# A decoder layer's expert stage: rows scattered by slot, or gathered by token number

## The chip, the cores and the metric

One core of one Trainium2 chip. The metric is device time in microseconds (us) of one execution of the whole program; lower is better. Engines as the profile names them: PE is TensorE, PEld its weight loads, DVE VectorE, ACT ScalarE, POOL GpSimd, SP SyncE; a q behind an engine's name is its sequencer.

## The reference

A decoder layer over 8 sequences of 256 tokens, width 256, in float32: a gate computed from x, two attention blocks with layer norms, and an expert layer. The change lies nearly all in the expert layer (T = 2048 tokens, 4 groups of 2 experts, hidden width 512); x5 below is its input, and the norms and residuals around it (x4 among them) belong to the same stage.

```python
gp = softmax(xt @ w_group + b_group)             # 4 groups
g_idx, g_prob = argmax(gp), max(gp)
ep = softmax(einsum('td,gde->tge', xt, w_expert) + b_expert)
ep_sel = ep[g_idx]
e_idx_local, e_prob = argmax(ep_sel), max(ep_sel)
flat_e = g_idx * 2 + e_idx_local                 # one expert of 8 for each token
combine = one_hot(flat_e, 8) * (g_prob * e_prob)
h = relu(einsum('td,edf->etf', xt, w1) + b1)     # 256 -> 512
y = einsum('etf,efd->etd', h, w2) + b2           # 512 -> 256
out = einsum('te,etd->td', combine, y)
```

The layer computes only the chosen expert of each token. After it come, for each token, z = x5 + gate * y, a layer norm, u = that + x4, and a second layer norm, whose result is the output.

## The kernel before, in words

The program is three stages, one after the other, each closed by a barrier of all engines: `gate_stage` (0 to 87 us of the profile), `attention_stage` (89 to 739), `moe_stage` (740 to 924), which is called the expert stage here. Each engine has its own instruction stream, and semaphores order them; SP issues most loads.

Gate stage. TensorE transposes x (L315) and makes the products of queries and keys, one load of 256 KB for each sequence into one of two buffers. GpSimd issues, near its start, a write of 5.9 MB of blanks to `xs_d` (L290 to L298). SP also loads here what the attention stage needs first, `chunk` among it.

Attention stage. An order written out by hand walks through the pairs of sequences. At its start SP queues `w1` (L828) behind the first loads, and VectorE rounds `chunk` (L1281). SP stores each finished sequence's x4 (L813) and x5 (L820) to DRAM, as 128 partitions of two tokens' rows, 2 KB together.

Expert stage. `TILES` = 23 tiles of 128 rows: tokens sorted by expert, each expert's list padded up to full tiles.
- Router. VectorE (L1675 to L1762) turns the logits into a group, an expert and a gate for each token, with exponents from ScalarE (L1638, L1640), counts from two products on TensorE, and ranks by scans; `slot` (L1748) is the place of each token in the sorted list, `texp_i` the expert of each tile, `sel` the matrix that picks a tile's bias row.
- Biases. ScalarE (L1636) and GpSimd (L1557) split b1 and b2 into two rounded parts, `bs`.
- Rows. SP loads x5 and x4 of all tokens into `xr` (16 loads); gate and token number stand in the same rows. GpSimd sends each of 16 groups of 128 rows to `xs_d` by slot (indirect DMA, L1563). When all have landed, SP reads `xs_d` back tile by tile into `XB` = 6 buffers (L1541) and the token numbers into `ids` (L1543).
- Loop over tiles, with c counted in each engine's stream. TensorE: transposes of x (L1604) for tile c+2, bias product (L1610) and two products with `w1` (L133) for c+1, bias product (L1619) and four products with `w2` for c-1, transposes of `hb` for c (L1629). The expert's number is read into a register (L1520) and picks the weights. ScalarE: xT out of PSUM (L1647), `hb` with relu (L1652), hT (L1657), o (L1663). VectorE: z (L1768), statistics (L1773, L1794), aggregates (L1777, L1798), centring (L1782), variances, u (L1789), mr (L1806), two tiles interleaved. GpSimd: two powers (L1570, L1574) and the scatter of o to the output by token number (L1580).

A wait for tile c's event is written `done(engine, semaphore, c)`; it falls away for negative c. The lines that read an expert's number are

```python
        def expert(eng, c):
            return eng.value_load(texp_i[0:1, c:c + 1], min_val=0, max_val=E - 1)
```

## Time and profile before

| What | us |
|---|---|
| median of 3 runs | 931.59 |
| the three runs | 926.28, 931.59, 934.66 |
| the profiled execution | 925.8 |
| its span | 923.9 |

In that span TensorE is busy 695.4 us (75%), VectorE 470.2 (51%), ScalarE 261.7 (28%) and GpSimd 182.5 (20%); the mean granted clock of TensorE is 0.847 of 2.4 GHz. The three stages have different limits, so these shares are means over them. In a line of the timeline the first number is the start in us from the span's start, the second the duration, "out<-in" names the tiles, and the bracket gives the engine's idle time before it and what ended that. Instructions of one kind that follow one another closely are one line, with their count.

### The profile page before, as it was taken

Reading aid. Unit: us, or ns where it says so; the run is one execution under the profiler, and the core shown is the slowest. Engines: PE = TensorE matmul, PEld = TensorE weight load, DVE = VectorE, ACT = ScalarE, POOL = GpSimd, SP = SyncE. Lnnn points to the kernel's source line nnn. Section 1 sums busy time; section 2 is a strip of 40 time slices with the busy share of each in tenths; the row PEclk is TensorE's granted clock in tenths of the full one; section 3 lists DMA queues with packets and bytes.
Section 4 is the critical chain, followed back from the end, with each engine's and each line's share of the span. In section 5 each row is a group of like instructions: output and inputs, shape, how many; then the busy total and the mean of one; then the engine's idle time right before and its main releaser. Section 6 shows DMA issues by size and latency. Waiting matters only on the chain. (4 is left out here: it accounts for less than half of the span.)

```text
span 923.9 us, 11767 instructions
## 1 busy us (share of the span) xinstructions
PE 695.4 (75%) x4012; PEld 443.1 (48%) x4012; DVE 470.2 (51%) x1248; ACT 261.7 (28%) x397; POOL 182.5 (20%) x211
## 2 busy tenths in 40 slices
PE   3961577979888797887887978879786700999993
PEld 3750444555555454555545555545453400565652
DVE  1884354555646456475474655745555270144443
ACT  1110122404244140433422314324042200234342
POOL 1001602102021010202112202011010015034445
PEclk9995778879898797989979799988796755899997
DMA  9590623052321214422305043210422088212210
GB/s 268 165 297 26 223 61 69 2 115 37 73 54 48 69 30 88 77 53 41 81 30 115 2 80 77 53 35 3 80 45 50 12 275 305 55 58 76 74 56 14
DMA packets 66014, 77.87 MB, mean 84 GB/s; under 512 B 10758, under 2 KB 53459, under 8 KB 65832
## 3 DMA queue, kind: packets, MB, share of 16 engines
q1 hardware_dynamic: 51576, 54.17, 23.5%
q10 hardware_dynamic: 10512, 10.62, 5.3%
q0 software_dynamic: 3872, 12.37, 4.2%
q8 instruction: 32, 0.52, 0.3%
q14 instruction: 22, 0.18, 0.1%
HBM read 32.76 MB, written 19.57 MB: 57 GB/s over the span
## 5 line engine op out<-in xcount | busy, mean ns | idle before, releaser
L1342 DVE TENSOR_REDUCE a_nmax<-wide 128x4 f32<-128x1024 f32 x128 | 151.5, 1216 | 75.0 <-PE wide L974 74.4
L1192 ACT ACTIVATE a_E<-wide 128x1024 f32<-128x1024 f32 x128 | 123.4, 1016 | 24.5 <-PE wide L974 24.1
L856 POOL TENSOR_TENSOR a_rstd<-a_var,nhalf 128x2 f32<-128x2 f32 x40 | 27.9, 698 | 513.9 <-DVE a_var L1307 513.9
L133 PE MATMUL bank<-a_th,dw 128*128 128x256 f32 x320 | 107.4, 482 | 10.1 <-DVE a_x L1317 6.6
L974 PE MATMUL wide<-a_K,a_Q 48*128 48x256 f32 x512 | 76.5, 400 | 32.7 <-DMA a_Q<-a_stage 21.5
L1165 ACT ACTIVATE a_th<-bank 128x512 f32<-128x512 f32 x48 | 28.7, 597 | 207.7 <-PE bank L921 207.7
L133 PE MATMUL bank<-dw,a_th 128*128 128x256 f32 x320 | 87.1, 406 | 0.0
L133 PEld LDWEIGHTS bank<-a_th,dw 128*128 128x128 f32 x320 | 69.3, 233 | 35.7 <-issue 15.2
L974 PEld LDWEIGHTS wide<-a_K,a_Q 48*128 48x128 f32 x512 | 49.8, 247 | 73.9 <-issue 46.4
L974 PE MATMUL wide<-a_Q,a_K 50*128 50x256 f32 x512 | 62.9, 337 | 19.6 <-ACT a_E L1192 10.8
L133 PEld LDWEIGHTS bank<-dw,a_th 128*128 128x128 f32 x320 | 62.4, 205 | 27.4 <-ACT a_th L1165 10.1
L963 PE MATMUL bank<-a_E,a_va 128*32 128x256 f32 x1024 | 73.5, 408 | 0.0
L974 PEld LDWEIGHTS wide<-a_Q,a_K 50*128 50x128 f32 x512 | 39.3, 196 | 52.1 <-ACT a_E L1192 24.5
L1293 DVE TENSOR_TENSOR a_stage<-bank,a_stage 128x256 fp32r<-128x256 f32 x64 | 24.0, 416 | 76.6 <-ACT a_stage L1173 76.6
L1768 DVE SCALAR_TENSOR_TENSOR m_z<-wide,m_xs 128x256 f32<-128x256 f32 x23 | 11.1, 484 | 95.1 <-PE wide L133 95.1
L1364 DVE COPY a_cu<-bank 128x256 f32<-128x256 f32 x64 | 26.9, 421 | 42.4 <-PE bank L963 42.4
L133 PE MATMUL bank<-w,m_xT 128*128 x92 | 47.4, 639 | 0.0
L133 PE MATMUL wide<-m_w,m_hT 128*128 x184 | 45.9, 392 | 0.9 <-ACT m_hT L1657 0.9
L1203 ACT ACTIVATE a_mrow<-bank 8x256 fp32r<-8x256 f32 x32 | 11.9, 373 | 115.7 <-PE bank L1025 114.3
L963 PEld LDWEIGHTS bank<-a_E,a_va 128*32 128x32 f32 x1024 | 27.8, 113 | 25.3 <-issue 8.8
L1300 DVE BATCH_NORM_STATS2 a_bn<-bank 128x6 f32<-128x256 f32 x48 | 18.3, 423 | 36.8 <-PE bank L133 36.0
L133 PEld LDWEIGHTS wide<-m_w,m_hT 128*128 128x128 f32 x184 | 33.1, 189 | 7.5 <-issue 1.3
(256 smaller groups left out, 977.8 us busy)
## 6 DMA issues: line engine op xcount, KB each, us to landing
a_K<-a_stage SPq DMA_DIRECT2D x64, 128.0 KB, 3.5
a_Q<-a_stage SPq DMA_DIRECT2D x64, 128.0 KB, 5.3
xs_d<-g_blank POOLq DMA_DIRECT2D x1, 5911.0 KB, 28.5
m_xs<-xs_d SPq DMA_DIRECT2D x23, 257.0 KB, 2.7
w<-in_w_dram SPq DMA_DIRECT2D x1, 4096.0 KB
a_K<-a_stage ACTq DMA_DIRECT2D x32, 128.0 KB, 3.0
a_Q<-a_stage ACTq DMA_DIRECT2D x32, 128.0 KB, 4.8
x_d<-a_x SPq DMA_DIRECT2D x16, 256.0 KB, 4.8
```

What stands on the lines that cost most here:

```text
L133: last = pe.matmul(out, left[c], right[c], start=(start and c == 0), stop=(stop and c == n - 1))
L856: pool.tensor_tensor(rstd[l][:, :], var[l][:, :], nhalf[:, 0:T], ALU.pow).then_inc(rs_ok[l].s, 1)
L963: last = pe.matmul(bank[32 * h:32 * h + 32, 0:S], va[l][:, kt, HC * (h // 2) + 2 * g + h % 2, :], Ex[g % 2][:, kt, h, :], start=(kt == 0), ...
L974: last = pe.matmul(pW[r % 2][:, c * 512 + e * S:c * 512 + (e + 1) * S], left[l][part_, s, tok(t)], right[l][part_, s, :], start=True, stop ...
L1165: act.activation(halves(dst[l]), pT[l][:, :], ACT.Copy).then_inc(done[l].s, 1)
L1192: act.activation(Ex[g % 2][:, kt, :, :], pW[r % 2][:, :].rearrange("p (h s) -> p h s", h=4), ACT.Exp, scale=HD ** -0.5).then_inc(ex.s, 1)
L1203: act.activation(mrow[:, h, 0, :], pT[l][0:HC, h * S:(h + 1) * S], ACT.Copy).then_inc(mx_hi[l].s, 1)
L1293: last = dve.tensor_tensor(stage[l][:, x_, c, 1, :], bank[l][:, c * S:(c + 1) * S], stage[l][:, x_, c, 0, :].bitcast(F32), SU)
L1300: last = dve.bn_stats(bn[l][:, t, :], y(t))
L1342: dve.tensor_reduce(nmax[l][:, t, :].rearrange("p (h c q e) -> p h q c e", h=HALVES, c=C, q=2)[:, jj // 2, jj % 2, :, :], pW[r % 2][:, :]. ...
L1364: dve.tensor_copy(cu[:, g, :], (pT, pD)[g % 2][l][:, 0:S]).then_inc(cu_ok[l].s, 1)
L1768: dve.scalar_tensor_tensor(z[c % 2][:, :], pY[c % 2][:, 0:D], xs[c % XB][:, GATE:GATE + 1], xs[c % XB][:, 0:D], MM, AD).then_inc(z_ok, 1)
```

## The change

- Gate stage: the write of blanks is gone. The rounding of `chunk` moves from the attention stage's start to the gate stage's end.
- Attention stage: x5 and x4 are stored into one array `xc_d`, a row of 2 KB for each token (x5 in its first half, x4 in its second), in runs of 1 KB. The table `b2` (8 rows of 256, spread to all partitions, 1 MB) is loaded behind `w1`.
- Expert stage, rows: the `xr` loads, the scatters and the read back are gone. VectorE builds from the ranks two sets of operands, `want` (for each token and tile: token number, gate, and one for the tile that it lies in) and `place` (its place in the tile); TensorE multiplies them in 16 products that add up to a list of token numbers, gates and used places, 128 x 69. VectorE makes from it `ids` (to read by), `oids` (to write by; out of range for unused places) and `gates`. GpSimd then fetches each tile's rows from `xc_d` by an indirect DMA: eight tiles before its loop, and tile c+8 at the head of turn c, into eleven buffers. A fetch waits until u of the tile 11 before is done.
- Expert stage, biases: `b1` (2 MB, spread) is loaded ahead of `w2`. Both bias products leave TensorE; VectorE adds `b1` in taking the hidden tile out of PSUM (`inner`) and `b2` in taking y out (`first_a`), each with a row of the table picked by a register. Relu moves into ScalarE's hT pass, and ScalarE's hb pass goes. z reads y from SBUF.
- VectorE's loop has a new order, listed at the end of the diff.

```diff
-            sp.dma_start(ahead["chunk"][:, :], I["chunk"]).then_inc(ahead_in, 16)
+            sp.dma_start(chunk[:, :], I["chunk"]).then_inc(chunk_in, 16)
...
-            pool.memset(blank[:, 0:2 * D + 1], 0.0).then_inc(zero_ok, 1)
-            pool.memset(blank[:, 2 * D + 1:ROW].bitcast(I32), B * S).then_inc(zero_ok, 1)
-            pool.wait_ge(zero_ok, 2)
-            pool.dma_start(xs_d.rearrange("(p n) d -> p n d", p=P),
-                           blank[:, :].unsqueeze(1).to_broadcast([P, TILES, ROW])).then_inc(zero_out, 16)
...
+            dve.wait_ge(chunk_in, 16)
+            dve.tensor_copy(ahead["chunk_r"][:, :], chunk[:, :])
...
-                    sp.dma_start(x4_d[2 * i + l:2 * i + l + 1, :, :].rearrange("b p n -> p (b n)"), halves(x1[l])
-                                 ).then_inc(x4_w[l].s, 16)
+                    sp.dma_start(xc_d[(2 * i + l) * S:(2 * i + l + 1) * S, D:ROW].rearrange("(t p) d -> p t d", p=P),
+                                 x1[l][:, :, :]).then_inc(x4_w[l].s, 16)
...
-                    sp.dma_start(x5_d[2 * i + l:2 * i + l + 1, :, :].rearrange("b p n -> p (b n)"), halves(x2[l])
-                                 ).then_inc(x5_w[l].s, 16)
+                    sp.dma_start(xc_d[(2 * i + l) * S:(2 * i + l + 1) * S, 0:D].rearrange("(t p) d -> p t d", p=P),
+                                 x2[l][:, :, :]).then_inc(x5_w[l].s, 16)
...
+            sp.dma_start(b2[:, :, :], I["b2"].partition_broadcast(P)).then_inc(w1_in, 16)
...
-            step(dve.tensor_copy(chunk_r[:, :], chunk[:, :]))
...
-XB, UB = 6, 4
-GATE, TOKEN = 2 * D, 2 * D + 1
...
+XB, UB = 11, 4
+AHEAD = 8
...
-            sp.dma_start(bias[:, 0:F], I["b1"]).then_inc(b_in, 16)
-            sp.dma_start(bias[:, F:], I["b2"]).then_inc(b_in, 16)
             sp.dma_start(cst[:, :], I["cst"].partition_broadcast(P)).then_inc(cst_in, 16)
-            for b in range(B):
-                sp.dma_start(xr[:, b * T:(b + 1) * T, 0:D], x5_d[b].rearrange("p (t d) -> p t d", t=T)).then_inc(x5_in, 16)
-            for b in range(B):
-                sp.dma_start(xr[:, b * T:(b + 1) * T, D:2 * D], x4_d[b].rearrange("p (t d) -> p t d", t=T)
-                             ).then_inc(x4_in, 16)
+            sp.dma_start(b1[:, :, :], I["b1"].partition_broadcast(P)).then_inc(b_in, 16)
             sp.dma_start(w2[:, :, :, :], I["w2"].rearrange("e (c p) f -> p e c f", p=P)).then_inc(w_in, 16)
-            sp.wait_ge(b_lo, 1)
-            sp.dma_start(bs[E:2 * E, :].bitcast(F32), bl[:, :].bitcast(F32)).then_inc(bl_in, 16)
-            sp.wait_ge(xs_w, 16 * NT)
-            for c in range(TILES):
-                done(sp, u_ok, c - XB)
-                sp.dma_start(xs[c % XB][:, :], xs_d[c * P:(c + 1) * P, :]).then_inc(xs_in[c % XB], 16)
-                if c == XB - 1:
-                    sp.dma_start(ids[:, :, :], xs_d.rearrange("(t p) d -> p t d", p=P)[:, :, GATE:TOKEN + 1].bitcast(I32)
-                                 ).then_inc(ids_in, 16)
...
-            pool.wait_ge(b_hi, 1)
-            pool.tensor_tensor(bl[:, :], bias[:, :], bs[0:E, :].bitcast(F32), SU).then_inc(b_lo, 1)
-            pool.wait_ge(x5_in, 16 * B)
-            pool.wait_ge(x4_in, 16 * B)
-            pool.wait_ge(id_ok, 2)
-            pool.wait_ge(slot_ok, 1)
-            for n in range(NT):
-                pool.indirect_dma_start(out=xs_d, out_offset=bass.IndirectOffsetOnAxis(ap=slot[:, n:n + 1], axis=0),
-                                        in_=xr[:, n, :], in_offset=None).then_inc(xs_w, 16)
+
+            def gather(c):
+                done(pool, u_ok, c - XB)
+                pool.indirect_dma_start(out=xs[c % XB][:, :], out_offset=None, in_=xc_d,
+                                        in_offset=bass.IndirectOffsetOnAxis(ap=ids[:, c:c + 1], axis=0)
+                                        ).then_inc(xs_in[c % XB], 16)
+
+            pool.wait_ge(id_ok, 1)
+            for c in range(AHEAD):
+                gather(c)
             flat_out = out.rearrange("b s d -> (b s) d")
             for c in range(TILES + 4):
+                if there(c + AHEAD):
+                    gather(c + AHEAD)
...
-                                                ap=ids[:, c - 3, 1:2], axis=0),
+                                                ap=oids[:, c - 3:c - 2], axis=0),
...
+            pe.matmul(bank[5][:, 0:P], ones[:, :], low[:, :], start=True, stop=True).then_inc(line_mm, 1)
             pe.wait_ge(oh_ok, 1)
             flat = oh[:, :, :].rearrange("p n e -> p (n e)")
             pe.matmul(bank[6][:, 0:NT * E], low[:, :], flat, start=True, stop=True)
             pe.matmul(bank[7][:, 0:NT * E], ones[:, :], flat, start=True, stop=True).then_inc(cnt_mm, 1)
+            pe.wait_ge(want_ok, 3)
+            for n in range(NT):
+                if n % 4 == 0:
+                    pe.wait_ge(place_ok, n // 4 + 1)
+                last = pe.matmul(bank[0][:, 0:3 * TILES], place[:, n, :], want[:, n, :, :].rearrange("p k c -> p (k c)"),
+                                 start=(n == 0), stop=(n == NT - 1))
+            last.then_inc(id_mm, 1)
             pe.wait_ge(tab_ok, 1)
-            pe.wait_ge(sel_ok, 1)
-            pe.wait_ge(bl_in, 16)
-            pe.wait_ge(w_in, 16)
+            pe.wait_ge(oid_ok, 1)
...
-                    pe.matmul(pH[l][:, :], sel[:, c + 1, :], bs[:, 0:F], start=True, stop=False)
...
-                    done(pe, z_ok, c - 3)
-                    pe.matmul(pY[l][:, 0:D], sel[:, c - 1, :], bs[:, F:], start=True, stop=False)
+                    done(pe, y_ok, c - 3)
                     done(pe, hT_ok, c - 1)
+                    if c == 1:
+                        pe.wait_ge(w_in, 16)
...
-            act.wait_ge(b_in, 32)
-            act.activation(bs[0:E, :], bias[:, :], ACT.Copy).then_inc(b_hi, 1)
...
-                if there(c + 1):
-                    l = (c + 1) % 2
-                    done(act, h_mm, c + 1)
-                    done(act, h_tr, c - 1)
-                    act.activation(hb[l][:, :], pH[l][:, :], ACT.Relu).then_inc(hb_ok, 1)
                 if there(c):
                     l = c % 2
                     done(act, h_tr, c)
                     done(act, y_mm, c - 2)
-                    act.activation(halves(hT[l]), pHT[l][:, :], ACT.Copy).then_inc(hT_ok, 1)
+                    act.activation(halves(hT[l]), pHT[l][:, :], ACT.Relu).then_inc(hT_ok, 1)
...
-            dve.tensor_tensor(xr[:, :, GATE:GATE + 1].rearrange("p n o -> p (n o)"), r16[3][:, :], r16[5][:, :], MM
-                              ).then_inc(id_ok, 1)
+            step(dve.tensor_tensor(gate[:, :], r16[3][:, :], r16[5][:, :], MM))
...
-            dve.tensor_copy(xr[:, :, TOKEN:TOKEN + 1].rearrange("p n o -> p (n o)").bitcast(I32), token[:, :]
-                            ).then_inc(id_ok, 1)
+            dve.memset(past[:, :, TILES:TILES + 1], 0.0)
+            dve.wait_ge(line_mm, 1)
+            step(dve.tensor_scalar(line[:, :], bank[5][:, 0:P], -float(P), None, AD))
...
-            dve.tensor_copy(slot[:, :], r16[0][:, :]).then_inc(slot_ok, 1)
+            over = past[:, :, 0:TILES]
+            step(dve.tensor_scalar(r16[1][:, :], r16[0][:, :], 1.0 / P, None, MM))
+            step(dve.tensor_tensor(over, r16[1][:, :].unsqueeze(2).to_broadcast([P, NT, TILES]),
+                                   cst[:, NT:].unsqueeze(1).to_broadcast([P, NT, TILES]), ALU.is_ge))
+            step(dve.tensor_reduce(r16[2][:, :], over, AX.X, AD))
+            step(dve.scalar_tensor_tensor(r16[4][:, :], r16[2][:, :], -float(P), r16[0][:, :], MM, AD))
+            dve.tensor_tensor(want[:, :, 2, :], over, past[:, :, 1:], SU).then_inc(want_ok, 1)
+            dve.wait_ge(want_ok, 1)
+            for k, what in enumerate((token, gate)):
+                dve.tensor_tensor(want[:, :, k, :], want[:, :, 2, :], what[:, :].unsqueeze(2).to_broadcast([P, NT, TILES]), MM
+                                  ).then_inc(want_ok, 1)
+            for n in range(0, NT, 4):
+                dve.tensor_tensor(place[:, n:n + 4, :], line[:, :].unsqueeze(1).to_broadcast([P, 4, P]),
+                                  r16[4][:, n:n + 4].unsqueeze(2).to_broadcast([P, 4, P]), ALU.is_equal).then_inc(place_ok, 1)
             step(dve.tensor_tensor(cmp_t[:, :, :], cst[:, NT:].unsqueeze(2).to_broadcast([P, TILES, E]),
                                    ends[:, :].unsqueeze(1).to_broadcast([P, TILES, E]), ALU.is_ge))
             step(dve.tensor_reduce(texp[:, :], cmp_t[:, :, :], AX.X, AD))
             step(dve.tensor_scalar(texp[:, :], texp[:, :], float(E - 1), None, ALU.min))
             dve.tensor_copy(texp_i[:, :], texp[:, :]).then_inc(tab_ok, 1)
             dve.wait_ge(tab_ok, 1)
...
+            dve.wait_ge(id_mm, 1)
+            dve.tensor_copy(ids[:, :], bank[0][:, 0:TILES]).then_inc(id_ok, 1)
+            step(dve.tensor_scalar(free[:, :], bank[0][:, 2 * TILES:3 * TILES], -float(B * S), float(B * S), MM, AD))
+            step(dve.tensor_copy(gates[:, :], bank[0][:, TILES:2 * TILES]))
+            dve.tensor_tensor(oids[:, :], free[:, :], bank[0][:, 0:TILES], AD).then_inc(oid_ok, 1)
+            dve.wait_ge(b_in, 16)
             dve.wait_ge(c_in, 16)
+            def inner(c):
+                e = expert(dve, c)
+                done(dve, h_mm, c)
+                done(dve, h_tr, c - 2)
+                dve.tensor_tensor(hb[c % 2][:, :], pH[c % 2][:, :], b1[:, bass.ds(e, 1), :].rearrange("p o f -> p (o f)"), AD
+                                  ).then_inc(hb_ok, 1)
+
+            def first_a(c):
+                e = expert(dve, c)
+                done(dve, y_mm, c)
+                done(dve, z_ok, c - 2)
+                dve.tensor_tensor(y[c % 2][:, :], pY[c % 2][:, 0:D], b2[:, bass.ds(e, 1), :].rearrange("p o f -> p (o f)"), AD
+                                  ).then_inc(y_ok, 1)
+
             def first_b(c):
-                done(dve, y_mm, c)
+                done(dve, y_ok, c)
                 done(dve, c_ok, c - 2)
-                dve.scalar_tensor_tensor(z[c % 2][:, :], pY[c % 2][:, 0:D], xs[c % XB][:, GATE:GATE + 1], xs[c % XB][:, 0:D],
+                dve.scalar_tensor_tensor(z[c % 2][:, :], y[c % 2][:, :], gates[:, c:c + 1], xs[c % XB][:, 0:D],
...
+            for c in range(-1, TILES + 3):
+                if there(c + 1):
+                    inner(c + 1)
+                if there(c - 2):
+                    second_a(c - 2)
+                    second_b(c - 2)
+                if there(c - 3):
+                    shift(c - 3)
+                if there(c - 1):
+                    first_a(c - 1)
+                if there(c - 2):
+                    second_c(c - 2)
+                if there(c - 1):
+                    first_b(c - 1)
+                if there(c - 2):
+                    second_d(c - 2)
+                if there(c - 1):
+                    first_c(c - 1)
+                    first_d(c - 1)
+                    first_e(c - 1)
```

## Rows read from the trace of the kernel before

**Rows 1.** Timeline of TensorE, gate stage (start and duration in us; in brackets idle, releaser).
```profile
23.14 0.66 PE L315 MATMUL wide<-ident,g_x 128*128 128x128 f32 x4 [4.52 <-DMA g_x<-in_x_dram]
```

**Rows 2.** DMA issues from 0 to 60 us (KB each, median us to landing).
```profile
xs_d<-g_blank POOLq DMA_DIRECT2D x1, 5911.0 KB, 28.5
...
g_x<-in_x_dram SPq DMA_DIRECT2D x8, 256.0 KB, 4.2
```

**Rows 3.** Timeline, start of the attention stage.
```profile
91.18 0.92 DVE L1281 CAST a_chunk_r<-chunk 4x512 fp32r<-4x512 f32 x1 [4.95 <-issue]
...
120.03 1.23 PE L974 MATMUL wide<-a_K,a_Q 48*128 48x256 f32 x8 [7.24 <-DMA a_Q<-a_stage]
```

**Rows 4.** Timeline, expert stage up to the first tile.
```profile
744.13 1.79 POOL L1557 TENSOR_TENSOR m_bl<-m_bias,m_bs 8x768 fp32r<-8x768 f32 x1 [3.04 <-ACT m_bs L1636]
744.22 0.22 DVE L1681 TENSOR_REDUCE m_r<-m_gx 128x16 f32<-128x64 f32 x1 [2.80 <-ACT m_gx L1638]
...
744.76 1.24 DVE L1683 TENSOR_TENSOR m_gp<-m_gx,m_r 128x64 f32<-128x64 f32 x1
...
758.70 0.29 DVE L1747 TENSOR_REDUCE m_r<-m_rank 128x16 f32<-128x128 f32 x1
...
760.08 1.07 POOL L1563 DMA_INDIRECT xs_d<-m_xr,m_slot  x1 [14.16 <-DVE m_slot L1748]
...
779.20 0.96 POOL L1563 DMA_INDIRECT xs_d<-m_xr,m_slot  x1 [0.30 <-issue]
782.29 2.72 SPq L1541 DMA_DIRECT2D m_xs<-xs_d  x6
...
785.14 1.36 PE L1604 MATMUL bank<-ident,m_xs 128*128 128x128 f32 x4 [32.60 <-DMA m_xs<-xs_d]
```

**Rows 5.** Busy us by engine, 840:860 (PE, PEld, DVE, ACT, POOL; clock, DMA share, GB/s).
```profile
840.00:860.00 20.00, 20.00 (x78) 11.97 (x76) 9.28 (x40) 7.92 (x16) 8.36 (x12) 1.00 0.26 75
```

**Rows 6.** Timeline of TensorE, one turn of the expert loop.
```profile
844.28 1.99 PE L133 MATMUL wide<-m_w,m_hT 128*128 x8
...
846.86 0.49 PE L1610 MATMUL bank<-m_bs,m_sel 16*128 16x512 f32 x1
847.27 1.98 PE L133 MATMUL bank<-w,m_xT 128*128 x4
849.19 0.38 PE L1619 MATMUL wide<-m_bs,m_sel 16*128 16x256 f32 x1
849.50 1.99 PE L133 MATMUL wide<-m_w,m_hT 128*128 x8
```

**Rows 7.** Busy tenths of the DMA engines, 90 to 121 us in 40 slices.
```profile
DMA  4989998999999999999997100000000099998000
```

**Rows 8.** Timeline of VectorE, one operation of 512 columns.
```profile
25.29 0.68 DVE L437 TENSOR_TENSOR g_xl<-wide,g_xh 128x512 fp32r<-128x512 f32 x1
```

**Rows 9.** Timeline of TensorE, narrow products at the attention stage's end.
```profile
736.89 1.65 PE L133 MATMUL bank<-wr,a_tx 128*128 128x12 f32 x8 [0.69 <-ACT a_tx L1165]
```

**Rows 10.** DMA issues from 730 us to the end.
```profile
m_w<-in_w_dram SPq DMA_DIRECT2D x1, 4096.0 KB, 24.5
...
xs_d<-m_xr,m_slot POOLq DMA_INDIRECT x16, 5.7
```

**Rows 11.** Timeline around the first and the last sum of the loop.
```profile
799.40 0.48 DVE L1768 SCALAR_TENSOR_TENSOR m_z<-wide,m_xs 128x256 f32<-128x256 f32 x1 [35.06 <-PE wide L133]
...
909.92 0.48 DVE L1768 SCALAR_TENSOR_TENSOR m_z<-wide,m_xs 128x256 f32<-128x256 f32 x1 [0.88 <-PE wide L133]
910.12 1.03 POOL L1580 DMA_INDIRECT out_dram<-m_o,m_ids  x1 [0.19 <-issue]
910.32 0.48 DVE L1789 SCALAR_TENSOR_TENSOR m_u<-m_z,m_rstd,m_xs 128x256 f32<-128x256 f32 x1
```

**Rows 12.** Instructions of L1520, 844.5:845.4 (ns min/median/max, first and last start).
```profile
L1520 PEldq TENSOR_LOAD <-m_texp_i x1: 309/309/309, 844.7 to 844.7; - x1
...
L1520 PEldq SEQ_ASSERT  x1: 18/18/18, 845.3 to 845.3; - x1
```

More of the change, by code:

```diff
@@ L39 @@
 TILES = NT + E - 1
-ROW = 2 * D + 2
+ROW = 2 * D
 QUADS = H // 4
@@ L159, in __call__, with gate_stage @@
         self.eng.wait_ge(self.sem, self.i * self.per + self.base + self.n)
-def gate_stage(nc, I, sem, ident, nhalf, stat, xsum, chan, wtok, dw, ahead, pT, pD, pS, vT_d, xs_d):
+def gate_stage(nc, I, sem, ident, nhalf, stat, xsum, chan, wtok, dw, ahead, pT, pD, pS, vT_d):
     with ExitStack() as ctx:
@@ L617, in opened, with attention_stage @@
             eng.sem_inc(e.s, 1)
-def attention_stage(nc, I, sem, ident, nhalf, chan, wtok, logit, dw, w1, ahead, pT, pD, pW,
-                    vT_d, x4_d, x5_d):
+def attention_stage(nc, I, sem, ident, nhalf, chan, wtok, logit, dw, w1, b2, ahead, pT, pD, pW,
+                    vT_d, xc_d):
     with ExitStack() as ctx:
@@ L627, in both @@
             return [sb(f"{name}{l}", shape, dt) for l in range(2)]
-        cin, x, pos, rows, brow, bfeat, chunk, part, wr = (
-            ahead[n] for n in "cin x pos rows brow bfeat chunk part wr".split())
-        chunk_r = sb("chunk_r", [2 * C, C * S], F32R)
+        cin, x, pos, rows, brow, bfeat, chunk_r, part, wr = (
+            ahead[n] for n in "cin x pos rows brow bfeat chunk_r part wr".split())
         bsplit = sb("bsplit", [2 * C, 3, P], F32R)
@@ L1458, in moe_stage @@
         w2 = sb("w2", [P, E, FC, D])
-        bias = sb("bias", [E, F + D])
-        bs, bl = sb("bs", [2 * E, F + D], F32R), sb("bl", [E, F + D], F32R)
-        which = some(3, "which", [2 * E, 1])
-        at16 = sb("at16", [2 * E, 2 * E])
-        sel = sb("sel", [2 * E, TILES, P], F32R)
-        xr = sb("xr", [P, NT, ROW])
+        b1 = sb("b1", [P, E, F])
+        past = sb("past", [P, NT, TILES + 1])
+        want = sb("want", [P, NT, 3, TILES])
+        place = sb("place", [P, NT, P])
+        line = sb("line", [P, P])
+        gate = sb("gate", [P, NT])
+        gates = sb("gates", [P, TILES])
+        free = sb("free", [P, TILES])
         gain = sb("gain", [P, D])
@@ L1494, in one @@
             return sem("m_" + name)
-        w_in, b_in, x5_in, x4_in, c_in, m0, masks, cst_in, bl_in, ids_in = (
-            one(n) for n in "w_in b_in x5_in x4_in c_in m0 masks cst_in bl_in ids_in".split())
-        g_in, g_ex, e_in, e_ex, oh_ok, cnt_mm, slot_ok, tab_ok, id_ok, rch = (
-            one(n) for n in "g_in g_ex e_in e_ex oh_ok cnt_mm slot_ok tab_ok id_ok rch".split())
-        b_hi, b_lo, sel_ok, xs_w = (one(n) for n in "b_hi b_lo sel_ok xs_w".split())
+        w_in, b_in, c_in, m0, masks, cst_in = (one(n) for n in "w_in b_in c_in m0 masks cst_in".split())
+        g_in, g_ex, e_in, e_ex, oh_ok, cnt_mm, line_mm, want_ok, place_ok, id_mm, id_ok, oid_ok, tab_ok, rch = (
+            one(n) for n in "g_in g_ex e_in e_ex oh_ok cnt_mm line_mm want_ok place_ok id_mm id_ok oid_ok tab_ok rch".split())
         xs_in = [one(f"xs_in{b}") for b in range(XB)]
@@ L1505, in moe_stage @@
             one(n) for n in "x_tr h_mm h_tr y_mm xT_ok hb_ok hT_ok o_ok rs1_ok rs2_ok".split())
-        z_ok, s1_ok, a1_ok, c_ok, var1_ok, u_ok, s2_ok, a2_ok, var2_ok, mr_ok = (
-            one(n) for n in "z_ok s1_ok a1_ok c_ok var1_ok u_ok s2_ok a2_ok var2_ok mr_ok".split())
+        y_ok, z_ok, s1_ok, a1_ok, c_ok, var1_ok, u_ok, s2_ok, a2_ok, var2_ok, mr_ok = (
+            one(n) for n in "y_ok z_ok s1_ok a1_ok c_ok var1_ok u_ok s2_ok a2_ok var2_ok mr_ok".split())
         pX, pH, pHT, pY = bank[0:2], bank[2:4], bank[4:6], bank[6:8]
@@ L1807, in shift @@
                                          ).then_inc(mr_ok, 1)
-            for c in range(TILES + 2):
-                now, old, older = there(c), there(c - 1), there(c - 2)
-                if now:
-                    first_b(c)
-                if old:
-                    second_a(c - 1)
-                if now:
-                    first_c(c)
-                if old:
-                    second_b(c - 1)
-                if now:
-                    first_d(c)
-                if old:
-                    second_c(c - 1)
-                if older:
-                    shift(c - 2)
-                if now:
-                    first_e(c)
-                if old:
-                    second_d(c - 1)
+            for c in range(-1, TILES + 3):
[18 more added lines that the diff above has]
+                    first_e(c - 1)
 def layouts(inputs):
```

52 lines of the change are left out of this document (21 added, 31 removed).

## The prediction

> **What bounds the kernel now.** I read the stages first, since the change touches all three. The program runs gate stage, attention stage, expert stage, each closed by a barrier, so a saving in one moves the end by its full amount only if it lies on that stage's own chain. I then read the rows of the instructions that the diff removes or moves, for what ended the idle time before them.
>
> In the gate stage TensorE stands 4.52 us for a load of x [rows 1]; such a load, 256 KB, needs 4.2 us in the median, and a 5911 KB write of zeros takes 28.5 us of the same DMA engines [rows 2]. In the attention stage nothing touched is waited for: the first scores wait for a Q transfer at 120.03 [rows 3]. The expert stage has two parts. Up to 785.14 it is a chain: routing numbers on VectorE, 16 scatters on GpSimd's queue, then the read back, while TensorE stands 32.60 us [rows 4]. After that it is a loop over 23 tiles in which TensorE is busy 20.00 of 20.00 us at granted clock 1.00 (2.4 GHz), VectorE 9.28, GpSimd 8.36 [rows 5]. So TensorE bounds the loop, at 849.50 - 844.28 = 5.22 us per tile [rows 6].
>
> **The gate stage.** The zero write goes. Its 28.5 us shared the DMA engines with the loads, and the code prefetches x one turn ahead, so I let the whole 4.52 us go. What ends next there is VectorE, which is late by the same wait, so it all moves. At the stage's end a cast of 4x512 is added; it comes from the attention stage, where it took 0.92 us beside GpSimd work [rows 3]. Nothing hides it now. By its width it could be a third to all of that; I take 0.5. Net -4.0 (bounds -3.5 to -5.5, the latter if other loads were late too).
>
> **The attention stage.** The cast that leaves covered nothing: VectorE was ahead of its next use. The table b2, 1 MB spread over the partitions, queues on SP behind w1. The DMA engines are done with w1 and the K rows in slice 22 of 40 of the 31 us from 90, near 107 us [rows 7]; 1 MB at the pace of the zero write [rows 2] needs 5 us and puts K near 112, and the Q transfer that is waited for begins in slice 33, at 114.8. Cost 0; if that cover were gone, up to 5 us. The x4 and x5 writes become runs of 1 KB in place of 2 KB, as the x loads are already; 0 (up to +0.5 after the last one).
>
> **Up to the first tile.** Removed: ScalarE's and GpSimd's splitting of the bias. VectorE waited 2.80 us for exponents that stood behind it on ScalarE, and a 128x64 product took 1.24 us while GpSimd split the low part, where a reduction of 128x128 takes 0.29 [rows 4]. That is -2.8 and -1.0: the rank sums, ready at 758.99, come at 755.2. The constants load is now first in SP's queue, so it is no new wait.
> Added on VectorE before TensorE can begin: two operations of 16 columns (0.2 each), five of 368 (a row of 512 takes 0.68 [rows 8]; by width 0.49, I take 0.55), one group of 512 (0.68): 3.8 us, so 759.0. The other three groups run beside TensorE. TensorE then makes 16 products with new weights, each in two passes. The four products of 12 columns at 736.89 count as eight passes too, 1.65 us together, 0.206 each [rows 9]; 32 of these, if 69 columns cost what 12 do since weights come new with each, are 6.6 us: 765.6. At half that, were the clock twice as high, 762.3 is the bound below.
> Then a VectorE copy and its signal (0.4), GpSimd's start (from the end of the rank sums to the first scatter 1.09, of it 0.2 the cast of the slots: 0.9 [rows 4]), 766.9. From issue to landing: 5.7 us for the scatters, beside the load of w2 [rows 10]; 3.1 for the last of them, issued at 779.20 and read back from 782.29 on, SP's own start of some 0.2 included [rows 4]. I take 2.9, since w2 should be in: 769.8 against 785.14, -15.3. Bounds -12.5 (landing in 5.7) and -18.6 (the products at half).
> Each later gather follows 1.27 us behind, as the scatters did (760.08 to 779.20 in 15 steps); 8 of them end before the first pow is asked of GpSimd, so the loop never waits for a row. What is queued behind them on GpSimd is that pow, needed 14 us later.
>
> **From the first tile to its sum.** 785.14 to 799.40, 14.3 us [rows 4, 11]. Three H biases and one Y bias go (0.41 and 0.31 at the high clock [rows 6], more at the low): -1.7. The second tile comes 1.27 us behind the first, where six loads came together before, and VectorE's y addition is new: +0.7. Net -1.0.
>
> **The loop.** TensorE loses 847.27 - 846.86 = 0.41 and 849.50 - 849.19 = 0.31: 4.50 us per tile. ScalarE loses the hb pass, and relu moves into its hT pass; it was no bound, so this only makes room. VectorE gains an addition of 512 (0.68) and one of 256 (0.42, between half of that and the 0.48 of a sum [rows 11]): from 9.28 x 5.22 / 20 = 2.42 to 3.5 us. The new order also strings z, statistics, aggregate and z again behind one another where two tiles were interleaved; each link costs what overlapped before, some 0.3 in all: 3.8.
> 22 distances from the first sum to the last, 799.40 to 909.92, 110.5 us now [rows 11], become 20 x 4.7 and 2 x 3.6 (no 512 addition and no load of it at the end): 101.2, -9.3. The tail behind the last sum, 14 us of pow, scatter and ScalarE, is the same code; 0.
>
> **Sum.** 4.0 + 15.3 + 1.0 + 9.3 = 29.6 from the profiled execution's 925.8 (span 923.9 and 1.9 around it): 896.2. The median of the runs shown is 931.6, 5.8 above the profiled one; I keep that distance: 902.
>
> **A rule that speaks against it.** Two operands in SBUF: such a product on VectorE took 1.24 us beside a GpSimd instruction [rows 4], yet the u sum at 910.32, which has them too, takes 0.48 inside the issue of an indirect DMA of 1.03, as long as the z sum before it with one operand in PSUM [rows 11]. The change turns z into such an instruction, since y now comes from SBUF and not from PSUM. The Trainium skill, page "SBUF — State Buffer", section "Who interferes with whom", says that a VectorE instruction with two SBUF inputs contends with a GpSimd instruction that reads SBUF, through a port pair that one of them holds for its whole instruction. By that rule z would meet GpSimd's pow and its indirect DMAs; the trace agrees for the product of [rows 4] and shows it nowhere in the loop.
>
> **Rivals.**
> TensorE stays the bound (loads covered): 20 x 4.50 + 2 x 3.6 = 97.2, 4 us less than forecast: 898. For it: the loads cost TensorE nothing. Against: TensorE has long products to hide them, VectorE hasn't.
> Loads bare: period 5.7, 20 x 5.7 + 2 x 4.1 = 122.2, loop +11.7: 923. Halfway, 5.2, 912.
> Transfers late: b1 (2 MB) stands before w2 (4 MB) in SP's queue; w2 alone took 24.5 us beside the scatters [rows 10], and 6 MB at that pace land at 778 if they start at 741, just before the second product asks for it near 780. If the spread table is read at half pace they land near 790: +9, 911.
> Slower than before: GpSimd becomes the bound, held by VectorE's operations on two SBUF operands. If each of its four instructions per tile is held 1.0 us, as the product was (1.24 against 0.29), it needs 3.6 + 4.0 = 7.6 per tile: 22 x 7.6 = 167, +56.7, less the 20.3 before the loop: 968 with the distance of the median. It decides against the change from 110.5 + 20.3 = 131 us, 5.95 per tile. Against it: the u sum beside the indirect DMA in [rows 11].
> The change doing nothing (numbers late by as much as the scatters saved) would need 15 us in 16 products; the bounds above exclude most of it.
>
> **How the numbers follow.** Forecast (VectorE at 4.5 to 5.0) 0.52; TensorE the bound 0.20; loads bare, 5.0 to 5.7, 0.16; transfers late 0.05; GpSimd held 0.04; the rest 0.03. Only the last sixth of the bare case falls within 1% (about what a measurement here can tell), most of GpSimd's beyond: faster 0.92, same 0.04, slower 0.04. Low end: TensorE's bound with the gains of gate and first tile at their ends, 898 - 1.5 - 3.3, and 5.3 us, by which the fastest run shown lies below the median: 888. High: period 5.5 (20 x 5.5 + 2 x 4.1 - 110.5 = +7.7 on the loop) with a first tile at its lower bound (-12.5) and the rest as above: 922, of which I take 920.
>
> **What the next profile would show.** No wait for x at 23 us, and the stage's end 4 us earlier. First transposes near 766 in place of 785 (4 us of it from the gate). TensorE idle before each group of hb transposes, waiting for VectorE's addition, and VectorE with a gap of about 0.4 before each addition; starts of the sums 4.7 apart. If VectorE waits for TensorE instead, the period is 4.5. I am wrong if sums stand over 5.2 apart, if the pow waits behind a gather, or if the products of the list take over 10 us.

## The result and the profile after

The changed kernel took 893.68 us (median of 4 runs, 887.84 to 894.61) against 931.97 for the kernel before (4 runs): a ratio of 0.958, 95% interval 0.952 to 0.964. The forecast was 902, range 888 to 920. Timed again later on another set of runs, the same kernel had 895.49 (4 runs) against 929.63 (11 runs), ratio 0.963, interval 0.957 to 0.969.

The profiled execution took 894.61, its span is 892.8; that of before was 925.8 and 923.9. By stages, from the first rows of each in the two traces:

| Part | predicted | measured | before, after |
|---|---|---|---|
| gate stage, to the first GpSimd sum of the next | -4.0 | -5.0 | 89.34, 84.33 |
| attention stage, to the router's first reduction | 0 | +2.4 | 651.1, 653.4 |
| from there to the first transposes | -15.3 | -14.7 | 44.7, 30.1 |
| first transposes to first sum | -1.0 | -0.6 | 14.26, 13.69 |
| first sum to last sum | -9.3 | -13.3 | 110.52, 97.19 |
| last sum to the end | 0 | +0.1 | 14.0, 14.1 |
| sum | -29.6 | -31.1 | 923.9, 892.8 |

The timeline of the changed kernel has these rows where [rows 1, 3, 4, 11] stood. L306 are the transposes of the gate stage, L1725 the last of the rank sums, L1577 the router's list, L1535 the fetch, L1589 the transposes of a tile, L1771 its sum z.

```profile
18.76 0.60 PE L306 MATMUL wide<-ident,g_x 128*128 128x128 f32 x4
...
81.05 0.41 DVE L545 CAST chunk_r<-g_chunk 4x512 fp32r<-4x512 f32 x1
84.33 1.27 POOL L864 TENSOR_TENSOR cin<-cin,pos 128x512 f32<-128x512 f32 x1 [13.34 <-SPq L817]
...
114.65 1.22 PE L967 MATMUL wide<-a_K,a_Q 48*128 48x256 f32 x8 [7.16 <-DMA a_Q<-a_stage]
...
752.28 0.28 DVE L1725 TENSOR_REDUCE m_r<-m_rank 128x16 f32<-128x128 f32 x1
...
756.49 7.07 PE L1577 MATMUL bank<-m_want,m_place 128*128 128x69 f32 x32 [10.43 <-DVE m_place L1738]
...
764.15 1.19 POOL L1535 DMA_INDIRECT m_xs<-xc_d,m_ids  x1 [25.71 <-DVE m_ids L1747]
...
767.83 0.66 PE L1589 MATMUL bank<-ident,m_xs 128*128 128x128 f32 x2 [4.27 <-DMA m_xs<-xc_d,m_ids]
...
781.52 0.48 DVE L1771 SCALAR_TENSOR_TENSOR m_z<-m_y,m_gates,m_xs 128x256 f32<-128x256 f32 x1
...
878.71 0.48 DVE L1771 SCALAR_TENSOR_TENSOR m_z<-m_y,m_gates,m_xs 128x256 f32<-128x256 f32 x1
```

The transposes at 18.76 have no bracket: nothing is waited for where [rows 1] had 4.52 us. The first scores still wait for Q, as in [rows 3], and come 30.3 us after the stage's start against 30.7: the b2 table is hidden. From the rank sums to the list's end and the first fetch the path is the one that was added up, with 7.07 us for the list.

In the loop, one turn of VectorE is

```profile
836.93 0.69 DVE L1758 TENSOR_TENSOR m_hb<-bank,m_b 128x512 f32<-128x512 f32 x1 [0.28 <-issue]
837.54 0.47 DVE L1792 SCALAR_TENSOR_TENSOR m_u<-m_z,m_rstd,m_xs 128x256 f32<-128x256 f32 x1
838.05 0.43 DVE L1797 BATCH_NORM_STATS2 m_bn<-m_u 128x6 f32<-128x256 f32 x1
838.39 0.14 DVE L1809 SCALAR_TENSOR_TENSOR m_mr<-m_mv,m_rstd 128x1 f32<-128x1 f32 x1
838.87 0.42 DVE L1765 TENSOR_TENSOR m_y<-wide,b 128x256 f32<-128x256 f32 x1 [0.34 <-issue]
...
839.33 0.48 DVE L1771 SCALAR_TENSOR_TENSOR m_z<-m_y,m_gates,m_xs 128x256 f32<-128x256 f32 x1
...
841.37 0.69 DVE L1758 TENSOR_TENSOR m_hb<-bank,m_b 128x512 f32<-128x512 f32 x1 [0.29 <-PE wide L1614]
```

The turn is 4.43 us, and VectorE stands only ahead of the two additions that take their table row by register, 0.28 and 0.34 us. "issue" says that the view names no other engine as the end of the wait. The rest, 3.81, is work strung together. The 20 us of [rows 5] look like this now (PE, PEld, DVE, ACT, POOL; clock, DMA share, GB/s):

```profile
820.00:840.00 20.00, 19.51 (x81) 13.15 (x81) 16.43 (x55) 6.15 (x13) 15.12 (x18) 1.00 0.26 82
```

By busy shares TensorE is still the fullest engine, and the chain of waits names another one, GpSimd, without a break:

```profile
836.35 0.08 POOL m_rstd L1549
836.43 0.64 issue
837.07 0.54 POOL m_rstd L1553
...
837.80 1.15 POOL out_dram L1559
...
839.25 0.98 POOL m_xs L1535
```

So three views name three engines, and the experiments had to decide.

### The profile page after: what moved, and what is told of

It reads as the page before. It is cut to its first block and busy times, and to the rows that moved or that the text cites. A ratio compares the mean times of both kernels' runs of the same rounds, so it can differ in the third digit from the quotient of the medians.

```text
span 892.8 us, 11984 instructions
## 1 busy us (share of the span) xinstructions
PE 680.1 (76%) x4000; PEld 443.3 (50%) x4000; DVE 501.4 (56%) x1304; ACT 247.0 (28%) x373; POOL 187.6 (21%) x214
## 5 line engine op out<-in xcount | busy, mean ns | idle before, releaser
L132 PE MATMUL bank<-a_th,dw 128*128 128x256 f32 x320 | 109.9, 490 | 10.1 <-DVE a_x L1309 6.7
L132 PE MATMUL bank<-dw,a_th 128*128 128x256 f32 x320 | 84.1, 395 | 0.0
L132 PEld LDWEIGHTS bank<-dw,a_th 128*128 128x128 f32 x320 | 59.9, 198 | 25.6 <-ACT a_th L1158 10.4
L132 PE MATMUL wide<-m_w,m_hT 128*128 x184 | 43.7, 380 | 2.5 <-ACT m_hT L1635 2.5
L1166 ACT ACTIVATE a_stage<-bank 128x512 fp32r<-128x512 f32 x32 | 19.1, 597 | 64.2 <-PE bank L132 57.1
## 6 DMA issues: line engine op xcount, KB each, us to landing
m_w<-in_w_dram SPq DMA_DIRECT2D x1, 4096.0 KB, 21.4
```

The costliest lines, as they stand in the source:

```text
L132: last = pe.matmul(out, left[c], right[c], start=(start and c == 0), stop=(stop and c == n - 1))
L1166: act.activation(stage[l][:, x_, :, 0, :], bank[l][:, :].rearrange("p (c s) -> p c s", c=C), ACT.Copy).then_inc(done[l].s, 1)
```

## The experiments

Theory A: VectorE sets the loop's period through its two register loads. Theory B: GpSimd does, as the chain of waits has it. What is compared is the distance from the first to the last sum, which differs by at most 1.2 us among the traces of one loop code; whole times differ by several us for another reason (see the attention stage, below). Most experiments have one run, whose whole time says little.

**No register.** `b1[:, 0, :]` and `b2[:, 0, :]` in place of the row by number; the biases of the other seven experts are left out:

```diff
-                e = expert(dve, c)
+                e = 0
```

> Both of VectorE's bias additions take row 0 of their table, for every tile, so that VectorE loads no register in its loop; all else is as in the changed kernel, whose sums stand 4.43 us apart in the steady part and 97.2 us from the first to the last. Theory A (VectorE sets the period, and its two idle gaps of 0.28 and 0.34 us in a turn are the register loads): the gaps go, VectorE needs 3.8, and TensorE's own turn of 4.31 shows: 94.6 to 95.5 us from first to last sum. Theory B (GpSimd sets the period, as the chain of waits runs through it alone from 799 us on): 97.0 to 97.4.

88.97 us, sums 4.10 apart. The gain is larger than theory A forecast, and theory B forecast none. TensorE's own turn is 4.10, not 4.31. The 4.31 is close to what TensorE counts as busy in a turn of the changed kernel, 19.51 x 4.43 / 20 = 4.32: some 0.2 us of that busy time was not needed.

**Each load twice.**

```diff
+                expert(dve, c)
                 e = expert(dve, c)
```

> Each of VectorE's two register loads in a turn is done twice. Theory A: a load is some 0.6 us of VectorE's sequencer, the first of each pair is partly hidden, the second not: +1.2 us per turn, sums 5.6 apart, 120 to 123 us from the first to the last. Theory B: VectorE has room, 97 to 99.

126.41 us, sums 5.88 apart in the steady part: again more than theory A forecast (120 to 123), and far from B. The gaps grow:

```profile
831.40 0.69 DVE L1759 TENSOR_TENSOR m_hb<-bank,m_b 128x512 f32<-128x512 f32 x1 [0.91 <-PE bank L132]
...
834.11 0.42 DVE L1767 TENSOR_TENSOR m_y<-wide,b 128x256 f32<-128x256 f32 x1 [1.10 <-issue]
```

0.28 became 0.91 and 0.34 became 1.10: a second load adds 0.63 to 0.76 us, where the first shows only 0.28 to 0.34. The first bracket names TensorE, though only loads were added: the releaser is inferred, and a register load is none that the view can name. The rows of the loads in the changed kernel (minimum, median and maximum in ns, then first and last start) show what is covered:

```profile
L1512 DVEq TENSOR_LOAD <-m_texp_i x2: 303/304/305, 836.1 to 838.1; - x2
```

They start at 836.1 and 838.1, some 0.8 us ahead of the additions at 836.93 and 838.87. In the meantime VectorE is still busy with the operation before, until 836.65 and 838.53, and that covers about 0.55 and 0.43 of the 0.8.

**One load kept.**

```diff
             def inner(c):
-                e = expert(dve, c)
+                e = held[c] = expert(dve, c)
...
             def first_a(c):
-                e = expert(dve, c)
+                e = held.pop(c)
```

> The register that the hidden-layer addition of a tile has loaded is kept for the y addition of the same tile two turns later: one load per turn in place of two. Theory A: the gap of 0.34 before the y addition goes, and TensorE's turn of 4.31 is the bound: 94.6 to 95.7 us from first to last sum. Theory B: 97.0 to 97.4.

89.08 us, sums 4.10 apart. TensorE is now busy without a pause, in a turn of 835.08 - 830.98 = 4.10 us. VectorE's first gap stays, with TensorE named as its end, and the second is gone:

```profile
820.00:840.00 20.00, 20.00 (x89) 14.03 (x88) 18.01 (x60) 6.68 (x14) 17.21 (x20) 1.00 0.28 87
```

```profile
830.98 1.89 PE L132 MATMUL wide<-m_w,m_hT 128*128 x8
832.70 0.60 PE L1614 MATMUL wide<-ident,m_hb 128*128 128x128 f32 x4
833.14 0.38 PE L1589 MATMUL bank<-ident,m_xs 128*128 128x128 f32 x2
833.36 1.88 PE L132 MATMUL bank<-w,m_xT 128*128 x4
835.08 1.89 PE L132 MATMUL wide<-m_w,m_hT 128*128 x8
```

```profile
831.39 0.69 DVE L1760 TENSOR_TENSOR m_hb<-bank,m_b 128x512 f32<-128x512 f32 x1 [0.28 <-PE bank L132]
...
833.01 0.42 DVE L1767 TENSOR_TENSOR m_y<-wide,b 128x256 f32<-128x256 f32 x1
```

The whole time of this run was 893.41, no better than the changed kernel's, since its attention stage, which the edit does not touch, took 8 us longer.

**A third power on GpSimd.**

```diff
+                    pool.wait_ge(spare_ok, c - 3 + 1)
+                    pool.tensor_tensor(spare[:, :], ones[:, 0:1], nhalf[:, 0:1], ALU.pow).then_inc(spare_ok, 1)
```

> GpSimd makes a third power per turn, of a constant, behind its scatter (0.54 us and some 0.1 around it); nobody uses it. Theory A: GpSimd's four instructions and the gaps between them fill 3.9 of 4.43 us, so the third power lies in its wait for the variance: 97 to 99 us from first to last sum. Theory B: +0.6 us per turn, 110 us.

97.28 us: no change, with GpSimd busy 17.53 of 20 us in place of 15.12. Theory B is out. GpSimd's wait for the variance (0.56 us ahead of its first power in the changed kernel) took up the addition and is nearly used up by it; the chain of waits had followed GpSimd from one instruction to the one before it.

**Biases back on TensorE, the fetch kept** (both bias products with `sel`, ScalarE's hb pass and VectorE's old order as in the kernel before; z takes y from PSUM):

```diff
+                    pe.matmul(pH[l][:, :], sel[:, c + 1, :], bs[:, 0:F], start=True, stop=False)
...
+                    pe.matmul(pY[l][:, 0:D], sel[:, c - 1, :], bs[:, F:], start=True, stop=False)
```

> The bias products go back to TensorE, relu with the hb pass back to ScalarE, and VectorE's order back to that of the kernel before; the fetch by token number stays. If the loop's gain is TensorE's two bias products and nothing of the fetch: sums 5.22 us apart and 110 to 111 us from the first to the last, the first transposes still some 30 us after the stage's start (up to 1 us later, for the split biases and their selection). If the fetch gave part of the loop's gain (no read back on SP, rows earlier): 100 to 107.

110.51 us, as the kernel before's 110.52, with the first transposes 31.5 us after the stage's start. The loop's gain comes from moving the biases alone, with the relu and the order that belong to it. The gain up to the first tile is mostly the fetch's, but not all: the rank sums end 15.6 us after the router's first reduction here, 14.8 in the changed kernel and 18.6 before, since ScalarE's split of the biases stands behind the exponents in this kernel. From the rank sums to the first transposes there are 26.15 us before, 15.27 in the changed kernel and 15.93 here, so that of the 14.7 us gained 10.9 belong to the fetch and 3.8 to the router, where nothing waits for the split any more.

**The write of blanks put back** (GpSimd's two memsets and the 5.9 MB DMA, into an array of its own):

> The gate stage's 5.9 MB write of blanks is put back as it was, into an array that nobody reads. If the write was what made TensorE wait for x, the attention stage's first rounding on VectorE starts 4.5 to 5.5 us later than in the changed kernel's 86.2: 90.5 to 91.5. If the gain came from elsewhere (the cast moved, the shorter queue), 86 to 87.

```profile
22.60 0.66 PE L315 MATMUL wide<-ident,g_x 128*128 128x128 f32 x4 [3.96 <-DMA g_x<-in_x_dram]
...
90.88 0.83 DVE L1283 CAST a_bsplit<-bfeat 4x384 fp32r<-4x384 f32 x1 [4.75 <-issue]
```

TensorE waits for x again, 3.96 us. The other twelve traces with the changed gate stage have the cast at 84.8 to 86.2, so the write cost 4.7 to 6.1 us.

**Four tiles ahead.** `AHEAD = 4`:

> Four tiles ahead in place of eight. If rows are early by many turns: 97 us from first to last sum, as with eight. If the depth matters: the fetch for tile c+2 is issued by GpSimd behind the power of tile c-3, so from the y products of c-3 to those of c-1 there stand VectorE's sum and statistics (2.0), two powers, a scatter, the fetch until its rows are used (3.7), transposes and two groups of products: some 12 to 13 us for two turns, sums 6.0 to 6.5 us apart, 128 to 140 us from first to last.

149.08 us, so the depth matters, and by more than the 128 to 140 that were expected. Distances alternate, 4.42 and 8.4 to 11.3:

```profile
814.04 0.48 DVE L1771 SCALAR_TENSOR_TENSOR m_z<-m_y,m_gates,m_xs 128x256 f32<-128x256 f32 x1
815.48 0.73 POOL L1549 TENSOR_TENSOR m_rstd<-m_var,nhalf 128x1 f32<-128x1 f32 x1 [0.54 <-DVE m_var L1784]
...
817.33 0.44 PE L1589 MATMUL bank<-ident,m_xs 128*128 128x128 f32 x2 [3.78 <-DMA m_xs<-xc_d,m_ids]
...
818.28 0.98 POOL L1535 DMA_INDIRECT m_xs<-xc_d,m_ids  x1 [0.30 <-issue]
```

TensorE stands 3.78 us for a tile's rows, and the next fetch is issued only at 818.28, behind the power that waited for a sum. The cycle of 12 to 13 us for two turns is there in the first pair (8.43 + 4.42); later pairs take 13.3 to 15.7, and what makes them longer was not followed.

**TensorE kept busy.** Idle products, whose result nobody reads, ahead of and behind the router's, `warm(12)`, `warm(30)`, `warm(3)`, `warm(14)`:

```diff
+            def warm(n):
+                for _ in range(n):
+                    pe.matmul(bank[4][:, 0:P], ones[:, :], low[:, :], start=True, stop=True)
```

> 59 idle products of 128x128 on TensorE before, between and behind the router's own, into a bank that is free then. In the changed kernel its clock is granted at 0.50 (1.2 GHz) from the expert stage's start until the second tile; the list takes 7.07 us and the way from the first transposes to the first sum 13.7. If that is the clock: the list takes 3.5 to 4, the first transposes come 26 to 27 us after the stage's start in place of 30, the first sum 10 to 12 us after them, 5 to 7 us in all. If the list is held by its weights or by VectorE, or the idle products run late: no gain, or up to 3 us more.

Half of the expected gain came: the first sum stands 11.27 us after the first transposes (13.69 in the changed kernel), but the list took 7.07 again. The windows (columns as in [rows 5]) show why:

```profile
754.00:757.30 3.30, 3.23 (x29) 3.04 (x28) 2.82 (x15) 0.00 (x0) 0.00 (x0) 1.00 1.09 353
757.30:759.20 1.90, 0.00 (x0) 0.00 (x0) 1.77 (x4) 0.00 (x0) 0.00 (x0) 1.00 1.09 347
761.00:768.00 7.00, 7.00 (x33) 7.00 (x34) 2.57 (x7) 0.00 (x0) 0.00 (x0) 0.50 0.31 100
```

The clock had risen to 1.00 (2.4 GHz); TensorE stood idle from 757.2 to 759.2, and in the list it was 0.50 (1.2 GHz).

**Both, with no gap** (the kept load, and `warm(12)`, `warm(40)`, `warm(4)`, `warm(18)`), and beside it the kept load alone and the changed kernel again, each with several timed runs:

> One register load per tile kept for both additions, and idle products on TensorE as before but 74 in place of 59, so that no gap of about 2 us is left ahead of the router's list, in which the clock fell back to 0.50 and the list took 7.07 us again. If TensorE's clock was all that lacked there: the list in 3.5 to 4 us, first transposes 26 to 27 us after the stage's start, the first sum 11.3 after them, 89.1 from first to last sum: 14 us less than the changed kernel in these three, a median of 878 to 882. If the list is held by its weights: 7 us again, and 10.5 us less. With fetches 3.5 us earlier the load of w2 may be late: then up to 3 us of it go.

> The kernel with one register load per tile again, timed. Theory A: 89.1 us from first to last sum as before, 8 us less than the changed kernel in the loop and nothing elsewhere: a median of 884 to 888. If the attention stage's own spread swallows it: up to 893.

> The changed kernel again, on the same chip and in the same rounds as the two before it: a median of 890 to 896, 97.2 us from first to last sum, and an attention stage whose length differs from the first profile's 652 us by up to 8 us, as it does among the other runs that have its code unchanged.

In the kernel with both, the clock was 1.00 ahead of the list and in it; in the list of the changed kernel it was 0.50:

```profile
750.90:761.00 10.10, 10.05 (x90) 9.86 (x89) 8.99 (x35) 0.00 (x0) 0.00 (x0) 1.00 1.05 345
761.50:765.20 3.70, 3.69 (x33) 3.70 (x34) 2.63 (x7) 0.00 (x0) 0.00 (x0) 1.00 0.66 215
```

```profile
756.00:764.00 8.00, 7.07 (x32) 6.90 (x32) 3.41 (x11) 0.00 (x0) 0.00 (x0) 0.50 0.33 105
```

The list with both:

```profile
761.51 3.76 PE L1585 MATMUL bank<-m_want,m_place 128*128 128x69 f32 x32 [0.56 <-DVE m_place L1747]
```

| Kernel | to first transposes | to first sum | to last sum | median (runs) | ratio, interval |
|---|---|---|---|---|---|
| changed, again | 29.98 | 13.58 | 97.87 | 895.49 (4) | 0.963, 0.957 to 0.969 |
| one load kept | 30.21 | 13.49 | 89.07 | 883.73 (4) | 0.950, 0.945 to 0.956 |
| both | 26.15 | 11.31 | 89.08 | 882.66 (6) | 0.949, 0.945 to 0.954 |

The ratios are to the kernel before. The kept load is worth 8.8 us in the loop here, and its median is 11.8 us (1.3%) below the changed kernel's, though its slowest run, 891.77, lies above the other's fastest, 891.24. The warm list gives 6.2 us more in the trace of its stage; the medians differ by 1.1, with runs from 877.3 to 885.7 and from 881.0 to 891.8, so that whole times do not show it. The distances came out as expected, the list at 3.76; the median was to be 878 to 882 and was 882.66.

**Three output buffers** in place of two:

> Three buffers for the output rows in place of two. In all runs with two register loads per tile two of the 22 distances are 4.77 in place of 4.43, at the same tiles; there ScalarE stands in front of o for the write of two tiles before, and TensorE then waits 0.49 us for the xT that is queued behind it on ScalarE. If that wait is the cause: no such distance is left, 96.4 to 96.6 us from first to last sum. If not (VectorE's own alternation, or instruction loading): 97.2 with both.

97.13 us, with the same two distances of 4.77. ScalarE's wait is not their cause; they are gone where a load was taken away, and what makes them stays open (0.7 us in all). The run also rules out a third theory, that the write of the output rows sets the period through ScalarE: in the changed kernel ScalarE waits for that write ahead of o in nearly every turn, and here it no longer does, with sums 4.43 apart as before. It shows, too, by which way VectorE holds TensorE:

```profile
840.51 0.60 ACT L1642 ACTIVATE m_o<-m_u,m_mr,m_rstd 128x256 f32<-128x256 f32 x1 [2.97 <-DVE m_mr L1810]
```

ScalarE makes o as soon as VectorE's mr is there, xT stands behind o in ScalarE's order (841.02), and TensorE's hidden products behind xT (841.63).

## Why the prediction was right, point by point

- **Gate stage**: right, -5.0 for -4.0. The cast took 0.41, for 0.5. With the write put back, the stage was 4.7 to 6.1 us longer. The rest of the difference fits TensorE's clock, which the forecast did not count here: in the products behind the wait for x it was granted at 0.60 of 2.4 GHz in the mean, and in the same products with no wait at 1.00. How much of this reached the stage's end was not tried. The two windows, before and after:

```profile
23.00:27.00 4.00, 3.86 (x13) 3.09 (x14) 2.32 (x6) 1.08 (x2) 0.00 (x0) 0.60 1.03 291
```

```profile
18.80:22.00 3.20, 3.20 (x18) 2.70 (x17) 1.76 (x4) 1.09 (x2) 0.00 (x0) 1.00 0.34 113
```

- **Attention stage**: its cover held. The +2.4 us cannot be given to the change: in the thirteen traces that have this stage's changed code, it took between 644 and 659.5 us (from its first cast on VectorE to the router's first reduction). No other stage differs as much among traces of the same code. The 5.8 us by which the profiled execution of before lay below its median were probably such a chance (only one trace of before is on record, so it isn't shown where they lie), and to carry them over was the forecast's largest error: 925.8 - 29.6 = 896.2 is nearer to 893.7 than 902. Of the 8.3 us by which the forecast missed, 5.8 are this, 1.6 the stages (31.2 for 29.6), and 0.9 that the profiled execution of the changed kernel lay above its median. By medians the change gained 38.3 us, by the two profiled executions 31.2; the stages account for the second number only.
- **Up to the first tile**: right, nearly term by term. The rank sums end at 752.56, 14.8 us after the router's first reduction at 737.77 (18.6 before); from there to the list 3.9, for 3.8; the list 7.07, for 6.6; from its end to the first fetch 0.6, for 1.3; from fetch to use, 764.15 to 767.83, 3.7, for 2.9. That the errors of the last two, -0.7 and +0.8, cancel is luck. The bound at half the price of the list was no idle one: with the clock up it took 3.76. The late transfers of the rivals did not come: the load of w2, issued at 738.6, took 21.4 us and was in at 760, before the first fetch.
- **The loop**: the mechanism was right in its main part, VectorE narrowly the bound through its register loads, but that it held was in part luck: VectorE's turn was put at 4.70 and is 4.43, and had TensorE's been the 4.50 of the forecast, TensorE would have stayed the bound. It is 4.10 (next point). Mis-sized was "3.8 + 2 x 0.45 = 4.7": the 3.8 was 3.81, the loads 0.28 and 0.34. From the start of a load to its addition the forecast had 0.85 to 0.95, with 0.5 covered; the rows show about 0.8, with 0.55 and 0.43 covered. 20 x (0.90 - 0.62) = 5.6 us more were gained; 0.8 went back in the last two distances (4.0 for 3.6) and 0.7 in the two of 4.77, which leaves the 4.0 by which the term was off. One step did not come as foretold: TensorE was to stand ahead of the hidden transposes, waiting for VectorE's addition. It does not; where it waits, it is ahead of the products and for ScalarE's copies, which stand behind o and so behind VectorE (see the three output buffers). The page of the changed kernel has (busy, mean ns, idle before and its releaser):

```profile
L132 PE MATMUL bank<-w,m_xT 128*128 x92 | 46.5, 630 | 3.5 <-ACT m_xT L1630 3.1
L132 PE MATMUL wide<-m_w,m_hT 128*128 x184 | 43.7, 380 | 2.5 <-ACT m_hT L1635 2.5
```

- **TensorE's turn** was put at 4.50 and is 4.10. The bias products were costed by the distance from their start to the next start, 0.72. The turn without them (the rows of the kept load) shows that they cost 1.12: beside the 0.72, the hidden products to the next group take 833.36 to 835.08, 1.72 in place of 1.92 [rows 6], and in the trace of before the y products (844.28 in [rows 6]) to the hidden transposes took 1.83, now 1.72, and the transposes of x to the next (846.86 in [rows 6]) 0.32, now 0.22:

```profile
846.11 0.60 PE L1629 MATMUL wide<-ident,m_hb 128*128 128x128 f32 x4
846.54 0.38 PE L1604 MATMUL bank<-ident,m_xs 128*128 128x128 f32 x2
```

  The neighbours of a removed instruction got shorter as well; why, no run shows. This hid in the forecast, because VectorE was the bound; with one load kept it is worth 8 us against 20 turns of 4.50.
- **GpSimd** was no bound, even with a third power. The rival in which VectorE's sums hold it did not come: z has two operands in SBUF and took 0.48 (last section). Its power waited for the variance and not behind a gather.

## What to carry to other kernels

When busy shares, the chain of waits and the gaps of an engine each name another bound, add work to one and take work from another; the period answers in one run. A table row picked by a register has a price on an engine with short instructions: keep the register if two instructions want the same one. Whether a fetch is issued far enough ahead can be estimated by walking from the instruction that the fetch is queued behind to the one that needs its rows, and dividing by the period; only depths of four and eight were run, and with four the estimate fell short of the measured loop (149 us for 128 to 140). Where an instruction is to be removed, its price is the turn with it less the turn without it; the distance from its start to the next start gave 0.72 where 1.12 was measured.

## What the runs showed of the hardware

- In the loop, an operation of two SBUF operands on VectorE was not lengthened by GpSimd's work. All 23 sums z, whose y comes from SBUF now, took what the sums of before took from PSUM (0.48, [rows 11]); the one at 839.33, shown above, lies inside the issue of a fetch on GpSimd, 839.25 to 840.23:

```profile
L1771 DVE SCALAR_TENSOR_TENSOR m_z<-m_y,m_gates,m_xs x23: 483/485/486, 781.5 to 878.7; 128x256 f32<-128x256 f32 x23
L1559 POOL DMA_INDIRECT out_dram<-m_o,m_oids x23: 967/1144/1167, 797.6 to 887.0; - x23
```

  GpSimd's scatter took 1.144 us in the median, where the one in [rows 11] took 1.03: if the two met anywhere, GpSimd waited. Which VectorE operation it met, if any, was not tried.
- Beside GpSimd's split of the biases it was otherwise. In [rows 4] a 128x64 product took 1.24 us and ended at 746.00, just behind the split (745.92). Without the split the same product takes 0.23. With the split back, later in the router (the run with the biases on TensorE), it is another product that is held: 1.11 us, for 0.29 in the changed kernel, and again it ends just behind the split (744.87 and 744.72). A reciprocal of one operand inside the split kept its 0.55. So a GpSimd operation on two SBUF operands held VectorE's operations on two, where the issue of an indirect DMA did not:

```profile
739.23 0.23 DVE L1661 TENSOR_TENSOR m_gp<-m_gx,m_r 128x64 f32<-128x64 f32 x1
```

```profile
742.93 1.79 POOL L1541 TENSOR_TENSOR m_bl<-m_bias,m_bs 8x768 fp32r<-8x768 f32 x1 [3.38 <-ACT m_bs L1639]
...
743.76 1.11 DVE L1699 TENSOR_TENSOR m_ep<-m_ee,m_em 128x128 f32<-128x128 f32 x1
```

- TensorE's clock, at 1.00 (2.4 GHz), was found at 0.50 (1.2 GHz) in the list behind an idle stretch of 2.0 us and three idle products, and the same 32 passes took 7.07 us at the low level and 3.76 at the high one.
